# Token loop of a vision tower: who makes the small one-hots of group 1, and where they stand in VectorE's order

**Trace summary.** The page is one execution under the profiler, slowest core; times in us unless marked ns, Lnnn a source line. Parts: engine busy times, 40 slices in busy tenths (PEclk is TensorE's granted clock), DMA queues, the critical chain, the costliest instruction groups (busy, mean ns, idle before and its releaser), DMA issues. The chain is left out here.

```text
span 965.2 us, 26891 instructions; the slowest of 8 cores (953.9 to 965.2 us)
## 1 busy us (share of the span) xinstructions
PE 803.0 (83%) x10289; PEld 631.3 (65%) x10289; DVE 815.5 (84%) x3100; ACT 516.8 (54%) x1254; POOL 308.8 (32%) x476
## 2 busy tenths in 40 slices
PE   4789999999999988756777676568979798998998
PEld 3567766666777666435565453346868777786988
DVE  3568898999899996469999999989989898889973
ACT  0126776667777665555555564235374646464620
POOL 1012332333323332224474343423313122223150
PEclk9779998999999997868789889779999999898959
DMA  8454543443344540070000000000000000000000
GB/s 251 60 93 84 97 88 57 64 53 53 53 58 73 68 62 2 1 230 1 2 5 11 11 5 5 9 5 25 3 19 4 19 3 7 11 2 14 10 4 9
DMA packets 43805, 39.37 MB, mean 41 GB/s; under 512 B 4830, under 2 KB 42297, under 8 KB 43356
## 3 DMA queue, kind: packets, MB, share of 16 engines
q1 hardware_dynamic: 43676, 37.64, 20.4%
HBM read 16.23 MB, written 1.63 MB: 19 GB/s over the span
## 5 line engine op out<-in xcount | busy, mean ns | idle before, releaser
L573 DVE TENSOR_REDUCE negmax<-S 99x2 f32<-99x394 f32 x256 | 133.0, 561 | 29.8 <-PE S L319 28.0
L451 ACT ACTIVATE probs<-ST 99x396 f32<-99x396 f32 x256 | 113.9, 497 | 60.8 <-PE ST L330 58.4
L1686 PE MATMUL f_IN<-f_zT,f_wd 128*128 128x256 f32 (+1 forms) x448 | 110.9, 401 | 0.9 <-PEq L736 0.9
L1686 PEld LDWEIGHTS f_IN<-f_zT,f_wd 128*128 128x128 f32 x448 | 85.4, 212 | 22.4 <-issue 6.8
L1229 DVE MATCH_REPLACE8 f_act<-a_top,f_act 128x198 f32<-128x198 f32 (+1 forms) x292 | 98.2, 349 | 0.0
L1719 PE MATMUL f_OT<-f_wu,f_act 128*128 128x128 f32 (+1 forms) x832 | 94.3, 280 | 0.6 <-issue 0.6
L1719 PEld LDWEIGHTS f_OT<-f_wu,f_act 128*128 128x128 f32 (+1 forms) x832 | 93.6, 192 | 1.3 <-issue 0.8
L1699 PEld LDWEIGHTS f_AA<-f_hotp,f_hot 64*128 64x128 bf16 x4800 | 64.6, 95 | 41.3 <-issue 40.1
L1771 ACT ACTIVATE f_act<-f_IN 128x512 f32<-128x512 f32 (+1 forms) x112 | 61.2, 552 | 56.6 <-PE f_IN L1686 56.3
L897 PE MATMUL f_IN<-a_kT,f_act 128*128 128x198 f32 (+1 forms) x208 | 59.3, 452 | 36.6 <-ACT f_act L1060 25.3
L1699 PE MATMUL f_AA<-f_hotp,f_hot 64*128 64x32 bf16 x4800 | 69.3, 176 | 24.4 <-DVE f_act L2049 18.0
(11 more groups left out here) (210 smaller groups left out, 1689.8 us busy)
## 6 DMA issues: line engine op xcount, KB each, us to landing
qs<-parts SPq DMA_DIRECT2D x96, 99.0 KB, 3.5
ks<-parts SPq DMA_DIRECT2D x96, 99.0 KB, 4.6
xbuf<-x_in SPq DMA_DIRECT2D x8, 588.0 KB, 10.1
wts<-layer_in SPq DMA_DIRECT2D x4, 772.0 KB, 5.3
f_wd<-wdown_in SPq DMA_DIRECT2D x1, 2048.0 KB, 10.6
f_wu<-wup_in SPq DMA_DIRECT2D x1, 2048.0 KB, 16.7
f_hx<-tokens SPq DMA_DIRECT2D x6, 128.0 KB, 2.3
f_hr<-tokens SPq DMA_DIRECT2D x6, 128.0 KB, 3.5
```

What stands on the lines that cost most here:

```text
L451: A.activation(probs[:, p, hh].rearrange("p k w -> p (k w)"), ST[:, hh, 0:2 * W], ACT.Exp, scale=float(HD) ** -0.5).then_inc(st_taken, 1)
L573: V.tensor_reduce(negmax[:, j, :, 2 * p + hh], S[:, hh, 0:2 * W].rearrange("p (q k) -> p q k", q=2)[:, :, 0:TOK], axis=AX.X, op=ALU.max, n ...
L1686: mm = nc.tensor.matmul(IN[k % 2][:, m * step:m * step + step], wd[:, 2 * k + m, :], zT[:, par, 0:step], start=True, stop=True)
```

**Starting point.**

| what | before |
|---|---|
| median of 3 runs | 965.16 us (963.66 to 965.26) |
| profiled execution, its own time | 966.94 us |
| its span on the slowest core (core 4) | 965.2 us |
| spans of all cores | 953.9 to 965.2 us |
| PE busy | 803.0 us (83%) |
| DVE busy | 815.5 us (84%) |
| ACT busy | 516.8 us (54%) |
| POOL busy | 308.8 us (32%) |
| mean granted TensorE clock, core 4 | 0.897 |
| chain that ended last, line 1789 (squares by ACT) | 4% of the span |

**Reference program.**

```python
q1, q2 = q[..., :64], q[..., 64:]                     # 8 heads
s1t, i1 = top_k(einsum('bhc,hnc->bhn', q1, keys[:, 0]), 8)
s2t, i2 = top_k(einsum('bhc,hnc->bhn', q2, keys[:, 1]), 8)
all_scores = s1t[..., :, None] + s2t[..., None, :]    # 64 pairs a head
all_idx = i1[..., :, None] * 64 + i2[..., None, :]
scores, best = top_k(all_scores, 8)
indices = take_along_axis(all_idx, best)
inner = einsum('bd,bhkd->bhk', x, w_down[indices])
vals = relu(inner) * softmax(scores)
out = einsum('bhk,bhkd->bd', vals, w_up[indices])
```

**Change tried.** ACT makes the small one-hots of groups 2 and 3 only, in steps 1 to 5, and DVE makes those of groups 0 and 1. The 32 squares cover 64 tokens instead of 96, and the relus are two instead of three. In DVE's order, group 1 follows group 0 at once, and the second half of the key numbers of step n+1 comes after the residual's addition and unit 0's weighing. PE's order is not touched: the two pairs of `inner` ahead of unit 2 are in the kernel before already.

```diff
-        squares = matches[:, 0:(GROUPS - 1) * TG * NP].rearrange("p (g a n l) -> p g a n l", g=GROUPS - 1, n=NP, l=TL)
+        squares = matches[:, 0:TP // 2 * NP].rearrange("p (g a n l) -> p g a n l", g=GROUPS // 2, n=NP, l=TL)
...
-        ones_made = Count(sem("f_ones_made"), GROUPS)
-        by_scalar = lambda n, g: 0 < n < NS - 1 and g > n // (NS - 2)
+        ones_made = Count(sem("f_ones_made"), GROUPS // 2 + 1)
+        by_scalar = lambda n, g: 0 < n < NS - 1 and g >= GROUPS // 2
...
                 for k in range(NP):
                     sq = nc.scalar.activation(squares[:, :, :, k, :].rearrange("p g a l -> p (g a) l"),
-                                              idx[:, par, 1, TG:TP].rearrange("p (a l) -> p a l", l=TL),
+                                              idx[:, par, 1, TP // 2:TP].rearrange("p (a l) -> p a l", l=TL),
                                               ACT.Square, scale=-1.0, bias=numbers[:, k:k + 1])
...
-                for g in range(GROUPS - 1):
-                    if not by_scalar(n, g + 1):
-                        nc.scalar.sem_inc(ones_made.sem, 1)
-                        continue
+                for g in range(GROUPS // 2):
                     nc.scalar.activation(squares[:, g], squares[:, g], ACT.Relu, scale=-1.0, bias=numbers[:, 1:2]
                                          ).then_inc(ones_made.sem, 1)
...
                 if by_scalar(n, g):
-                    upto(dve, ones_made, n - 1, g + 1)
-                    made = squares[:, g - 1:g]
+                    upto(dve, ones_made, n - 1, g)
+                    made = squares[:, g - GROUPS // 2:g - GROUPS // 2 + 1]
...
                     f.hot_group(n, par, 0)
                     if has1:
-                        f.key_numbers(fr, other, 1)
                         f.hot_group(n, par, 1)
+                    if has1:
                         dve.wait_ge(hr_loaded[other], pair * 16 + 16 * par)
                         f.add_back(n - 1, other)
...
                 f.weigh(n, par, 0)
                 if not has1:
                     f.weigh(n, par, 1)
-                if has1 and not behind:
+                if has1:
                     f.key_numbers(fr, other, 1)
```

**Outcome.** Run time went down by 1.9%.

| what | before | after |
|---|---|---|
| median of all runs | 969.17 us (10 runs) | 948.48 us (10 runs) |
| ratio after / before, undisturbed runs | | 0.9806 (0.977 to 0.9841) |
| profiled execution, its own time | 966.94 us | 949.92 us |
| its span on the slowest core | 965.2 us (core 4) | 948.1 us (core 6) |

The account below looks back on a forecast made before the run. VectorE and TensorE were taken to limit the token loop in turns. Four steps at 2.7 us gave 10.8 us, step 5 some tenths, less 0.8 us for the clock: about 10 us, so 955 us, range 949.5 to 960.5.

Parts of the forecast that it names:

- both engines share one hole at group 1: Token loop: ScalarE's 8.60 us of squares leave VectorE idle 2.82 us before group 1, TensorE 5.1 us ahead of unit 2.
- VectorE then sets the step: Behind group 2 VectorE is nearly the limit; a step of 50.19 us holds 45.80 us of its work.
- unit 0's weighing would end about 5 us sooner: VectorE goes straight from group 0 into group 1, so most of TensorE's 5.1 us ahead of unit 2 goes.
- group 2 comes sooner by the idle time less the new one-hot, 2.1 us: Key numbers now stand before group 2, so it gains only 2.82 - 0.68 = 2.1 us; unit 4 waits for it.
- squares and one-hots of groups 2 and 3 would be ready in time: In the token loop, ScalarE's squares of groups 2 and 3 should be ready in time; no size given.
- a step shrinks by 2.1 to 3.0 us, say 2.7: Each step shrinks by VectorE's idle time less the new one-hot; steps 1 to 4 give 10.8 us.
- where I had counted about 0.6: VectorE's wait of 0.7 us for unit 6 and a smaller one should go, as TensorE runs ahead.
- the clock would take 0.8 us back: A busier TensorE may draw more steps like step 3, 52.15 us at a granted 0.90; 0.8 us taken off.
- the worst case: Clock at 0.90 or lower in every step, plus a new group 2 wait: steps about 52 us, near 969; slower: 0.06.
- step 5 gives some tenths from shorter squares: Step 5 already had group 1 on VectorE; shorter squares there give some tenths of a us.

**Why the prediction was right in direction and too small in size.**

A period is here VectorE's time from the start of group 0's hotp in one step to the same point of the next; a unit is one of a step's eight blocks of 16 tokens, which TensorE multiplies and VectorE or GpSimd then weighs.

The main cause, as the runs show it: the change took waits off VectorE. In one period of the loop (the second of the four that begin in steps 1 to 4, on core 0) VectorE stood idle for 4.50 of 50.22 us, 2.83 us for ScalarE's squares and 1.0 us for TensorE's units 6 and 7, and after the change for 0.72 of 45.93 us. Against this stands the new one-hot, 0.69 us, and with it go 0.91 us of hotp instructions that GpSimd no longer delays. The kernel took 0.9806 of its time before, 17 to 19 us less; the four periods account for 16.2 us of it, by the median of the cores. Ahead of the loop nothing moved: step 0's group 0 began at 648.4 us before and 648.7 after (medians of the cores).

- **That both engines share one hole at group 1, and that VectorE then sets the step: right.** I had said that unit 0's weighing would end about 5 us sooner, that TensorE's 5.1 us ahead of unit 2 would mostly go, and that unit 4 would wait for group 2. In that period the weighing begins 8.8 us after group 0's hotp, where it was 14.1; TensorE has no wait ahead of unit 2, and 0.9 us ahead of unit 4. VectorE is busy for 98% of the period.
- **That group 2 comes sooner by the idle time less the new one-hot, 2.1 us: right.** From group 0's hotp to group 2's it was 15.3 us (745.92 to 761.24) and is 13.1 us (743.07 to 756.19).
- **That squares and one-hots of groups 2 and 3 would be ready in time: right.** On core 0 VectorE has no wait for them in steps 1 to 4.
- **That a step shrinks by 2.1 to 3.0 us, say 2.7: too small, and this is the step that failed.** It shrank by about 4.05 us, the mean of the four periods. Two things were mis-sized. The waits for units 6 and 7 went whole, 1.0 us in the period above, where I had counted about 0.6. And GpSimd's part was left out: its weighing of unit 1 used to be under way when group 2's hotp began, which made that instruction take 2.8 us; the key numbers now stand in between, and it takes 1.7 to 2.7 us, 2.1 at the median. The row that could have told it, 2.81 us beside 1.76 for the same shape, was in the timeline of the kernel before, and I took it for a fixed price.
- **That the clock would take 0.8 us back: wrong in sign.** I had feared that a busier TensorE would draw more steps at a granted 0.90, and in the worst case all of them. The granted clock in the loop rose instead, on core 0 from between 0.90 and 0.97 to 1.00: before the change it fell to 0.50 at TensorE's idle stretches, as the windows below show, and the change took most of these away (5.1 us of idle time before and 1.6 after, in that period). How much of the gain the clock gave is not separated by any run.
- **That step 5 gives some tenths from shorter squares: not settled.** From its group 0 to the end core 0 took 60.8 us before and 60.6 after, and the median of the cores 61.5 and 60.6; single cores differ by up to 2.3 us in one profile, and no run shows that the squares were the cause.

So four periods gave 16.2 us where I had 10.8, and the 0.8 us that I took off was not paid. The forecast was 955 us; the median of 948.48 us lies 1 us below the range.

The two halves of the change do not add up. With VectorE making the one-hot but the key numbers left in their old place, the four periods shrank by 8.4 us: in the second period on core 0, VectorE still waited 1.1 us for units 6 and 7, and group 2's hotp took 2.80 us. With the order alone they grew by 2.6 us, since the wait for squares became 5.9 us a step, and the kernel's time did not move (1.0005). Together they shrank by 16.2 us. The one-hot frees VectorE from ScalarE; once that is so, the order lets TensorE start unit 2 early (its hole there was 5.1 us before, 2.9 with the one-hot alone, and gone with both), so that it no longer holds VectorE up at the end of the step, and it puts instructions beside GpSimd's work that do not mind it. That this last part is on the path was shown by holding GpSimd's weighing of unit 1 back in the changed kernel until the key numbers were done: an instruction of VectorE took 3.37 us in place of 2.28, the period became 1.1 us longer, and the four together 4.4 us.

The clock is seen in the kernel before, in windows within its second and third period on core 0:

```profile
746.00:756.00 10.00, 10.00 (x254) 9.62 (x252) 7.17 (x35) 9.97 (x34) 0.00 (x0) 1.00 0.02 5
756.00:761.50 5.50, 0.36 (x5) 0.06 (x5) 5.50 (x6) 3.54 (x7) 1.57 (x2) 0.76 0.08 21
761.50:764.00 2.50, 2.50 (x98) 1.83 (x98) 2.50 (x2) 0.00 (x0) 0.92 (x1) 0.50 0.42 114
...
818.00:820.00 2.00, 2.00 (x5) 1.35 (x4) 2.00 (x15) 0.58 (x1) 1.84 (x2) 0.50 0.00 0
```

In the second period TensorE works at 1.00 until its hole; the hole ends at 761.47, and the matmuls behind it run at 0.50, which is 1.2 GHz of 2.4. A pair of score matmuls took 2.07 us there and takes 1.12 to 1.13 us in the same place after the change. In the third period TensorE had two shorter idle stretches, about 1.7 us at 804 to 806 and 1.8 at 810 to 812; the clock fell to 0.50 behind each and was still there at 818 to 820, unit 6 came late, VectorE waited 3.0 us for units 6 and 7, and the period was 51.92 us, the longest of the four. The Trainium skill, "TensorE: Matmul & The Clock Gate", Part 1, says that the gate passes half of the clock by default and that activity releases it; the trace agrees, with 1.00 ahead of the hole and 0.50 behind it.

**What to carry to other kernels.**

Where two engines are both within a few microseconds of the step's length, follow the waits of both round the whole period: an early hole on one comes back as the other's wait at the end, and a fix that moves only one of them gives a part, here 8.4 of 16.2 us. When the same shape of instruction has two durations in a timeline, look at what ran beside it on the other engines before taking either for its price. A hole on TensorE can cost more than its length, since here the matmuls behind it ran at half of the clock; filling one raised the clock in this kernel and did not lower it.

**What the runs showed of the hardware.**

- VectorE's product of two bf16 tensors in SBUF (128x3072) took 1.73 to 1.76 us alone, 2.8 us where a GpSimd multiplication had 1.2 us to go when it began, and 2.07 us where it had 0.5 us to go; the one-hot comparison (128x4096) took 2.28 us alone and 3.37 us beside one. In the other order GpSimd is the one held: with VectorE's product begun 0.3 us earlier, a multiplication took 4.74 us, where 1.3 is usual, and ended behind VectorE's product and comparison. VectorE's FIND_INDEX8, its MAX8 and its product with PSUM ran beside GpSimd at their usual times, and GpSimd's pair at its usual 2.5 us. The Trainium skill, "SBUF — State Buffer", section "Who interferes with whom", states that a VectorE instruction with two SBUF inputs contends with a GpSimd instruction that reads SBUF, and that issue order decides who blocks; both are seen here, with these numbers.
- ScalarE's 32 squares took 8.60 us for 96 tokens and 7.74 us for 64: a third fewer elements saved a tenth.
